# Windowed attention and feed-forward: gate half first, masked scores in their own buffers, transposes and values by pairs

## What was changed

In the feed-forward the gate half of a tile is multiplied first, into the banks that the other half had, and the banks' waits are exchanged accordingly; the next chunk's first scores move to two earlier places in the second product. All three masked buffers are of their own. VectorE shifts the chunk after next at unit 2 instead of 6, and adds the feed-forward's result behind unit 3 instead of ahead of unit 2. TensorE's attention loop goes by pairs of units: scores of a pair, transposes of two units, values of two units. The orders of ScalarE and of GpSimd in the attention are unchanged.

```diff
@@ -1053,14 +1053,12 @@
         hh = wide[:, 0:FFT, :].bitcast(BF16).rearrange("p j (r t) -> p r j t", r=2)
 
 
-        masked_ahead = sb("masked_ahead", [P, 2, CHUNK])
+        masked_all = sb("masked", [P, DEEP, CHUNK])
         probsT_flat = wide[:, DEEP:2 * DEEP, :]
         probsT = probsT_flat.rearrange("p s (e b j) -> p s e b j", e=2, b=2)
 
         def masked(u, e):
-            slot = u % DEEP
-            tile = masked_ahead[:, slot, :] if slot < 2 else wide[:, 0, :]
-            return tile[:, e * 2 * WINDOW:(e + 1) * 2 * WINDOW]
+            return masked_all[:, u % DEEP, e * 2 * WINDOW:(e + 1) * 2 * WINDOW]
 
         probs = norm_work[:, :, :].rearrange("p s (e j) -> p s e j", e=2)
         raw = sb("raw", [P, TILE_SLOTS, CHUNK])
@@ -1345,17 +1343,21 @@
                                       start=(b == 0), stop=(b == 1))
                     last.then_inc(o_done.sem, 1)
 
-                for u in range(UNITS + 5):
-                    if EARLY <= u < UNITS and u % 2 == 0:
-                        scores(n, u // 2)
-                    if 3 <= u < UNITS + 3:
-                        turn_probs(u - 3)
-                    if u >= 5:
-                        weigh_values(u - 5)
-
-                    if next_made is not None and u in (UNITS + 1, UNITS + 3):
+                last = UNITS // 2
+                for d in range(EARLY // 2 - 1, last + 2):
+                    if EARLY // 2 <= d < last:
+                        scores(n, d)
+                    if d == last and next_made is not None:
                         now(pe, s_masked, n)
-                        values(next_made, (u - UNITS) // 2)
+                        values(next_made, 0)
+                    if d <= last:
+                        for u in (2 * d - 2, 2 * d - 1):
+                            turn_probs(u)
+                    if d == last + 1 and next_made is not None:
+                        values(next_made, 1)
+                    if d >= EARLY // 2:
+                        for u in (2 * d - 4, 2 * d - 3):
+                            weigh_values(u)
 
             def project_out(n, layer):
                 now(pe, ot_ready, n)
@@ -1383,19 +1385,21 @@
                 for j in range(FFT):
                     rows = P if j < FFT - 1 else FF_LAST
                     if j >= 2:
-                        now(pe, hidden_ready, n, j - 1)
+                        now(pe, ge_ready, n, j - 1)
                     elif next_made is not None:
                         if j == 0:
                             now(pe, raw_ready, next_made, 5)
                             now(pe, raw2_ready, next_made, 5)
                         else:
                             now(pe, rk_ready, next_made, 3)
-                    for bank, first, done in ((2 + j % 2, 0, a_done), (4 + j % 2, FF, g_done)):
+                    for bank, first, done in ((2 + j % 2, FF, g_done), (4 + j % 2, 0, a_done)):
                         if j < 2 and bank >= 4 and next_made is not None:
                             if j == 0:
                                 sum_squares(next_made, 1, n)
                             now(pe, raw_ready, next_made, 7 + j)
                             now(pe, raw2_ready, next_made, 7 + j)
+                        if j >= 2 and bank >= 4:
+                            now(pe, hidden_ready, n, j - 1)
                         for kt in range(KT):
                             at = first + j * P
                             last = product_of_parts(nc, ps[0:rows, bank, :], lambda r: w1[:, r, kt, at:at + rows],
@@ -1408,16 +1412,16 @@
 
                 for j in range(FFT):
                     rows = P if j < FFT - 1 else FF_LAST
+                    if j == 2 and next_made is not None:
+                        now(pe, ge_ready, n)
+                        first_scores(next_made, 0)
                     if j == 4 and next_made is not None:
-                        now(pe, hidden_ready, n)
-                        first_scores(next_made, 0)
+                        first_scores(next_made, 1)
                     now(pe, hh_hi, n, j + 1)
                     for ot in range(KT):
                         for r in (HI, LO):
                             mm(ps[:, 6 + ot, :], w2[0:rows, r, j, ot * P:(ot + 1) * P], hh[0:rows, HI, j, :],
                                start=(j == 0 and r == HI), stop=False)
-                if next_made is not None:
-                    first_scores(next_made, 1)
                 for ot in range(KT):
                     for j in range(FFT):
                         rows = P if j < FFT - 1 else FF_LAST
@@ -1606,14 +1610,14 @@
                                     oT[:, HI, :, w * P:(w + 1) * P], ALU.subtract).then_inc(ot_ready.sem, 1)
 
                 for u in range(UNITS + 7):
-                    if u == 2 and last_chunk is not None:
-                        add_result(n - 1, last_chunk)
-                    if u == 6 and next_chunk is not None:
+                    if u == 2 and next_chunk is not None:
                         shift(n + 1, next_chunk, next_layer)
                     if u < UNITS:
                         mask_and_top(u)
                     if 1 <= u <= UNITS:
                         invert_sums(u - 1)
+                    if u == 3 and last_chunk is not None:
+                        add_result(n - 1, last_chunk)
                     if 3 <= u < UNITS + 3 and (u - 3) % 2 == 0:
                         copy_turned(u - 3)
                     if u >= 10 and (u - 10) % PAIRS == 0:
@@ -1653,7 +1657,7 @@
 
                 if j >= 2:
                     now(dve, hh_lo, n, j - 1)
-                v.scalar_tensor_tensor(hidden[0:rows, j % 2, :], ps[0:rows, 2 + j % 2, :], ff_cols[0:rows, 4 + j:5 + j],
+                v.scalar_tensor_tensor(hidden[0:rows, j % 2, :], ps[0:rows, 4 + j % 2, :], ff_cols[0:rows, 4 + j:5 + j],
                                        ge[0:rows, j % 2, :], ALU.add, ALU.mult).then_inc(hidden_ready.sem, 1)
 
             def add_result(n, chunk):
@@ -1809,7 +1813,7 @@
                     now(act, g_done, n, j + 1)
                     if j >= 2:
                         now(act, hidden_ready, n, j - 1)
-                    f(ge[0:rows, j % 2, :], ps[0:rows, 4 + j % 2, :], ACT.Gelu, bias=ff_cols[0:rows, 10 + j:11 + j])\
+                    f(ge[0:rows, j % 2, :], ps[0:rows, 2 + j % 2, :], ACT.Gelu, bias=ff_cols[0:rows, 10 + j:11 + j])\
                         .then_inc(ge_ready.sem, 1)
                     if j >= 1:
                         split_hidden(j - 1)
```

## What the kernel has to compute

```python
def _layer(x, wqkv, qs, ksc, wo, lg, lb, w1, b1, w2, b2):    # DEPTH = 2, 8 heads of 64
    h = shift_token(x)
    q, k, v = split(h @ wqkv, 3)
    q, k = rotary_xpos(l2norm(q) * qs, l2norm(k) * ksc)
    o = local_attention(q, k, v)          # windows of 128, each sees itself and the one before
    x = x + o @ wo
    h = shift_token(x)
    h = (h - mean(h)) / sqrt(var(h) + 1e-05) * lg + lb
    a, g = split(h @ w1 + b1, 2)          # 682 columns each
    x = x + (a * gelu(g)) @ w2 + b2
    return x
```

## Where the time went without the edit

| | |
|---|---|
| time, median of 3 (lowest to highest) | 2115.6 us (2111.72 to 2119.14) |
| profiled execution: its time, its span | 2117.89 us, 2116.1 us |
| mean granted TensorE clock | 0.954 of full speed |
| TensorE matmul busy | 1808.2 us, 85% |
| VectorE, ScalarE, GpSimd busy | 1263.9 us (60%), 1122.7 us (53%), 564.1 us (27%) |
| DMA | 106.82 MB, mean 50 GB/s |

### Its profile

One profiled execution on the slowest core, in us unless ns is written; L12 is line 12 of the kernel. 1 busy time (PEld: TensorE's weight loads), 2 busy tenths in 40 slices (PEclk: granted clock), 3 DMA queues, 4 the chain that ended last, 5 costly groups with the idle time before them and its releaser, 6 DMA issues. The chain is left out here.

```text
span 2116.1 us, 33052 instructions
## 1 busy us (share of the span) xinstructions
PE 1808.2 (85%) x10178; PEld 941.6 (44%) x10296; DVE 1263.9 (60%) x2781; ACT 1122.7 (53%) x2440; POOL 564.1 (27%) x799
## 2 busy tenths in 40 slices
PE   1659999869999998999989989999899999857886
PEld 1544444325445444354453544535445354324555
DVE  5435354255765757557566576665765656337986
ACT  2723343346555565555655556556555565326674
POOL 0425665512413224132231321412313123200000
PEclk9779999979999999999999999999999999968998
DMA  3631212141120210202212221020110200030110
GB/s 90 173 111 51 77 59 86 61 87 30 32 53 6 59 40 20 59 0 59 52 39 50 73 50 40 20 59 16 43 40 20 59 20 20 1 103 25 64 41 30
DMA packets 74765, 106.82 MB, mean 50 GB/s; under 512 B 8528, under 2 KB 50384, under 8 KB 74448
## 3 DMA queue, kind: packets, MB, share of 16 engines
q1 hardware_dynamic: 74704, 106.08, 19.5%
HBM read 57.59 MB, written 14.90 MB: 34 GB/s over the span
## 5 line engine op out<-in xcount | busy, mean ns | idle before, releaser
L1866 POOL TENSOR_SCALAR norm_work<-norm_work,inv_sums 128x256 f32<-128x256 f32 x512 | 239.9, 482 | 329.1 <-DVE inv_sums L1594 329.1
L1875 POOL TENSOR_TENSOR wide<-hidden,wide 128x512 bf16<-128x512 f32 x96 | 113.9, 1193 | 643.4 <-ACT wide L1804 643.4
L1766 ACT ACTIVATE norm_work<-masked_ahead,neg_top 128x256 f32<-128x256 f32 x352 | 174.8, 498 | 113.8 <-DVE neg_top L1586 112.5
L94 PE MATMUL banks<-oT,layer_parts 128*128 128x512 bf16 (+1 forms) x495 | 189.7, 383 | 35.7 <-DVE hidden L1656 30.1
L1327 PE MATMUL banks<-ident,norm_work 128*128 128x128 f32 x1024 | 168.9, 288 | 48.1 <-POOL norm_work L1866 28.1
L95 PE MATMUL banks<-oT,layer_parts 128*128 128x512 bf16 (+1 forms) x497 | 189.4, 381 | 13.6 <-DVE hidden L1656 11.9
L96 PE MATMUL banks<-oT,layer_parts 128*128 128x512 bf16 (+1 forms) x497 | 189.4, 381 | 0.8
L1586 DVE CUSTOM_DVE_ANT_0 masked_ahead<-banks,mask 128x256 f32<-128x256 f32 x340 | 128.2, 418 | 67.0 <-PE banks L1310 58.6
L1343 PE MATMUL banks<-wide,V 128*64 128x128 f32 x2048 | 166.6, 287 | 0.0
L1310 PE MATMUL banks<-kT,q_hat 64*128 64x256 f32 x1024 | 156.1, 415 | 6.2 <-DVE kT L1538 6.2
L1327 PEld LDWEIGHTS banks<-ident,norm_work 128*128 128x128 f32 x1024 | 110.4, 142 | 113.3 <-POOL norm_work L1866 75.9
(11 more groups left out here) (325 smaller groups left out, 3829.7 us busy)
## 6 DMA issues: line engine op xcount, KB each, us to landing
halves_swapped<-raw SPq DMA_DIRECT2D x256, 128.0 KB, 2.3
rope<-in_rope SPq DMA_DIRECT2D x64, 256.0 KB, 5.0
whole_layer<-in_weights SPq DMA_DIRECT2D x16, 523.0 KB, 5.7
next_layer<-apart SPq DMA_DIRECT2D x16, 261.5 KB, 4.4
tk_x<-in_x SPq DMA_DIRECT2D x8, 512.0 KB, 5.0
hankel<-lags SPq DMA_DIRECT2D x8, 512.0 KB, 6.2
layer_parts<-lags SPq DMA_DIRECT2D x8, 512.0 KB, 7.0
gate_branch<-ACC SPq DMA_DIRECT2D x8, 512.0 KB, 3.2
```

Of the source, the lines that this page charges most:

```text
L94: nc.tensor.matmul(out, w(HI), x(HI), start=start, stop=False)
L1766: f(probs[:, u % (DEEP + 1), e, :], masked(u, e), ACT.Exp, scale=-1.0, bias=neg_top[:, u % DEEP, e:e + 1], accum_out=sums[:, w, h:h + 1]). ...
L1866: g.tensor_scalar(probs[:, u % (DEEP + 1), e, :], probs[:, u % (DEEP + 1), e, :], inv_sums[:, w, 2 * p + e:2 * p + e + 1], 1.0, ALU.mult, ...
L1875: g.tensor_tensor(hh[0:rows, LO, j, :], hidden[0:rows, j % 2, :], hh[0:rows, HI, j, :], ALU.subtract)\
```

## A guess before measuring

The prediction took TensorE as the engine the others must keep fed in the window stage. From 2115.6 us it added 195 us for the chain and 14 us for hand-overs, less 90 us of waits: 2235 us, range 2170 to 2320 us.

## Measured

The kernel now needs 11.7% more time.

The changed kernel took 2364.32 us (median of 4, 2362.81 to 2367.09) against 2116.52 us of the kernel before, measured beside it: ratio 1.1175, 95% interval 1.1152 to 1.1198. It is slower, by 247.8 us; the prediction had the direction and a time of 2235 us, and its range ended at 2320 us.

What follows compares the result with a forecast made beforehand.

Steps and rivals of the forecast that it cites:

- The chain: Window-stage attention: scores, mask, softmax, copy and transpose become serial in six steps of sixteen turns, each 2.03 us longer, 195 us.
- 195 + 14 us: Attention steps with scores: 195 us for the serial chain, about 14 us for the hand-over from scores to mask.
- The clock: TensorE: idle gaps could also lower the granted clock; no size given, allowed for only in the upper bound.
- its upper bound: Top of the predicted range for the whole kernel, 2320 us, allowing for a lower granted clock.
- the sum: Whole kernel: 2115.6 + 195 + 14 - 90 = 2235 us.
- all 90 us of the old waits: TensorE's removable idle time in the window stage: `hidden`, normalised probabilities and ScalarE's copy, all expected to go.
- The waits for the normalised probabilities: TensorE in attention: 28.1 us, to go as units 2 and 3 are masked during the feed-forward's tail.
- The waits for the feed-forward's `hidden`: Feed-forward: 30.1 + 11.9 us, to go as gate first lets the gelu run under the other half's products.
- those for ScalarE's copies: TensorE's waits for copies of transposed probabilities: 20.0 us, to go through own buffers and the result's later addition.
- The prediction's other way: Attention: masks and softmax run ahead, pairing is free, all 90 us gained, 2026 us; faster by over 0.3%: chance 0.06.

## Review

### Why the direction was right and the size too small

The main cause: with TensorE's transposes and values in pairs, the second transpose of a step needs a PSUM bank that ScalarE frees, and ScalarE's program order puts that copy behind a softmax whose scores TensorE has only just issued. TensorE waits about 2.25 us in each of 96 steps (a step goes from one pair's scores to the next pair's), 214.9 us in the trace where it waited 20.0 us before, and as it idles, its granted clock falls and its matmuls in those steps go slower. With single units put back and all else kept, the kernel took 2056.05 us instead of 2364.32 us: the pairing costs 308 us.

*The chain.* The prediction held that scores, mask, softmax, copy and transpose would become serial in six steps of each of sixteen turns, and that a step would take 5.45 us, or some 0.15 us more for the hand-over. Right: the wait comes 96 times, and a step at full clock takes 5.56 us against 3.42 us before. Filling the gaps with matmuls whose results nobody reads, so that only the chain is left, gave 2244.32 us. That is 188 us above single units, near the 195 + 14 us predicted.

*The clock: the step that failed.* The prediction named a lower clock as a possibility for its upper bound, and put nothing for it into the sum; the bound lay 85 us above the sum. It is 120 us, about half of the whole loss: four matmuls put into each gap, work that serves nothing, took the kernel from 2364.32 to 2244.32 us. In the paired steps of one turn the granted clock is 0.80 on average, between the levels of 2.4 and 1.2 GHz, and the values of a pair take up to 1.98 us instead of 1.09 us; with the gaps filled they are 1.00 and 1.09 us. The gap itself does not change, since it belongs to the other engines; the slow matmuls ahead of and behind it are on the same path, so the step grows from 5.56 to 7.11 us. The Trainium skill, in "TensorE: Matmul & The Clock Gate", section "A second HAM failure mode: psum-queue depth-cycling", describes a kernel in which frequent short idles between groups of matmuls make the clock swing between its two levels; the trace here agrees, with gaps of 2.25 us and a clock of 0.80.

*The gains.* The prediction took all 90 us of the old waits as gained. The parts other than the pairing gained 58 us (2056.05 against 2114.11 us). The waits for the normalised probabilities all but went, from 28.1 to 3.3 us. The waits for the feed-forward's `hidden` only halved, from 42.0 to 20.1 us, and those for ScalarE's copies from 20.0 to 9.8 us; why half of the latter stayed is open. The waits for `hidden` were mis-sized because only the gelu was looked at, not VectorE, which makes `hidden` in turn with the next chunk's rotary products:

```profile
1062.73 2.18 DVE L1518 TENSOR_TENSOR with_cos<-raw,rope 128x1024 f32<-128x1024 f32 x1
1064.84 0.74 DVE L1660 SCALAR_TENSOR_TENSOR hidden<-banks,ff_cols,ge 128x512 f32<-128x512 f32 x1
1065.50 1.21 DVE L1530 TENSOR_TENSOR with_cos<-with_cos,halves_swapped 128x1024 f32<-128x1024 f32 x1
1066.63 2.17 DVE L1524 TENSOR_TENSOR halves_swapped<-halves_swapped,rope 128x1024 f32<-128x1024 f32 x1
1068.73 0.74 DVE L1660 SCALAR_TENSOR_TENSOR hidden<-banks,ff_cols,ge 128x512 f32<-128x512 f32 x1
```

In this timeline of the changed kernel VectorE goes from one instruction to the next without idling, and these two `hidden` start 3.89 us apart, as two do in the trace of the kernel before (at 971.43 and 975.32 us): an earlier gelu does not bring them forward.

*The sum.* The chain came to 188 us instead of 209, the clock to 120 us instead of nothing, and the gains to 58 us instead of 90. Together that is 131 us more than the sum, which fell short by 129 us; the clock alone is most of it.

*What the pairing needs.* It is not the pairs as such. The prediction's other way, in which the copy is not late and the pairing is free at 2026 us, failed with the orders as they were. With ScalarE's copy moved ahead of its softmax the kernel took 2221.15 us, and the waits moved to GpSimd's scaling, 165.5 us, because VectorE still masked the new unit ahead of inverting the last one's sums. With that order changed too it took 2079.28 us, faster than before the change, though 23 us slower than single units. What exactly makes up those 23 us was not taken apart.

### What to carry to other kernels

Regrouping one engine's instructions changes how far ahead each request is made, so the in-order programs of the engines that serve it have to be read in the same pass: here a copy stood behind a softmax of work only just issued. Count the idle time of such a loop first, and then price it a second time: where a busy TensorE begins to idle in every step, ask what its matmuls cost at the lower clock, and put that into the sum, not only into the bound. When one chain is cut, look for the next that ends just behind it; moving the copy ahead of the softmax turned 214.9 us of waits into 165.5 us of others here.

### What the runs showed of the hardware

Adding 384 matmuls that nobody needs made the changed kernel 120 us faster (2364.32 to 2244.32 us), since the granted clock stayed at 1.00. And the clock answered unevenly to the gaps: with gaps of 2.25 us per step it was 0.92 from 600 to 1900 us, and with gaps of 1.69 us, after ScalarE's copy was moved ahead of its softmax, 0.98 over the same stretch. So a cut of 49 us in waits was worth 143 us of time.
